# A two-layer decoder on one core: new orders of work for every engine and PSUM bank in both layers

## What was changed

Every engine's list of pieces in A and D is put into another order, and the two tables of bank uses with it. Some pieces also work for a sequence further behind, for example PE's turn of the A probabilities of P00, P01 and P11, which now comes in the next step. POOL's list of A is written out step by step and no longer a loop. Nine waits are added where the new order alone no longer gives one. Two smaller edits: one wait on a chain of DVE's is moved from `cosine_norms` to `cosines`, and the memsets that hold a wait write a column of their own for each kind. No arithmetic is added or dropped.

```diff
-        A_ORDER = [(0, "xT", 1), (4, "O1", -1), (2, "vT", -2), (0, "qk0", 1), (4, "S10", 0), (2, "S11", 0),
-                   (3, "D", -2), (7, "Y", -1), (1, "cT", 0), (5, "v0", 0), (1, "tT", 0), (6, "C", -5), (7, "qk2", 1),
-                   (5, "P00", 0), (4, "P01", 0), (6, "qk3", 1), (1, "tnr", -1), (2, "O0", 0), (3, "qk1", 1), (1, "v1", 0),
-                   (3, "tn", 0), (4, "P10", 0), (5, "P11", 0), (2, "x1T", -1), (0, "L", -3), (6, "S00", 1), (1, "S01", 1),
-                   (3, "x2T", -2)]
+        A_ORDER = [(2, "cT", 0), (0, "P01", -1), (7, "P00", -1), (6, "P11", -1), (4, "S00", 0), (1, "S01", 0),
+                   (7, "qk2", 0), (0, "O0", -1), (6, "x1T", -2), (3, "O1", -1), (7, "S10", 0), (6, "S11", 0),
+                   (0, "vT", -2), (2, "C", -5), (5, "v1", 0), (4, "D", -2), (0, "qk0", 1), (3, "x2T", -3),
+                   (2, "Y", -1), (5, "xT", 2), (1, "L", -3), (3, "qk3", 1), (2, "tT", 0), (0, "qk1", 1), (4, "v0", 0),
+                   (1, "tnr", -1), (6, "P10", 0), (3, "tn", 0)]
...
-        D_ORDER = [(4, "S00", 0), (3, "S01", 0), (1, "qT1", 0), (2, "nT", 1), (7, "PN", -1),
-                   (7, "XP10", -2), (4, "XP11", -2), (0, "XR", -2), (3, "Y", -1), (0, "XO", -2), (6, "S10", 0), (1, "S11", 0),
-                   (4, "q0", 1), (2, "vx", 0), (0, "Z", -2), (1, "q1", 1), (7, "x4T", -1),
-                   (5, "v0", 0), (0, "P00", 0), (6, "P01", 0), (4, "kx", 0), (1, "cT", 1), (2, "qx", -1),
-                   (7, "v1", 0), (3, "O0", 0), (5, "X00", -1), (4, "X01", -1), (3, "C", -3), (7, "X10", -1), (6, "X11", -1),
-                   (5, "x5T", -2), (2, "xT", 2), (0, "P10", 0), (5, "L", -2), (4, "P11", 0), (2, "k1", 2),
-                   (0, "qT0", 1), (4, "O1", 0), (7, "N", 1), (6, "k0", 2), (1, "XP00", -1), (3, "kT0", 1),
-                   (7, "XP01", -1), (5, "kT1", 1)]
+        D_ORDER = [(6, "L", -3), (3, "P11", -1), (0, "kT0", 0), (5, "qT1", 0), (2, "O0", -1), (7, "O1", -1),
+                   (5, "k1", 1), (0, "XP00", -2), (3, "PN", -1), (4, "XP01", -2), (2, "S00", 0), (1, "S01", 0),
+                   (0, "N", 0), (5, "nT", 1), (6, "k0", 1), (7, "kT1", 0), (3, "q1", 1), (6, "q0", 1), (1, "Y", -1),
+                   (7, "XP10", -2), (4, "XP11", -2), (3, "S10", 0), (7, "S11", 0), (6, "XR", -2), (2, "x4T", -1),
+                   (5, "XO", -2), (4, "qx", -1), (2, "v1", 0), (7, "kx", 0), (1, "v0", 0), (4, "X00", -1),
+                   (3, "X01", -1), (7, "Z", -2), (5, "vx", 0), (0, "P01", 0), (7, "P00", 0), (2, "xT", 2),
+                   (4, "cT", 1), (6, "qT0", 1), (5, "X10", -1), (7, "X11", -1), (2, "x5T", -2), (4, "C", -3),
+                   (1, "P10", 0)]
...
             def a_half(h):
-                a_biases(h(0))
...
-            AQ.run(pool, a_half)
+            AQ.run_straight(pool, a_half)
...
+                if w == "q":
+                    pool.wait_ge(r_norm_ready["k"], s.times(1, 1))
+                elif s.start > 0:
+                    pool.wait_ge(r_norm_ready["q"], s.times(1))
...
             def ctx_side(s):
-
+                if s.start >= UNROLL:
+                    read(act, AQ, "D", Seq(s.start - UNROLL, s.reg))
...
             def ctx_norm2(s):
+                if s.start > 0:
+                    dve.wait_ge(t_norm_ready, s.times(1))
...
+                    if s.start > 0:
+                        dve.wait_ge(a_chosen, s.times(SOFTMAX + CHOOSING))
                     nc.vector.memset(dve_waits[:], 0.0)
...
             def x_values(s):
+                if s.start >= UNROLL:
+                    read(dve, DQ, "XO", Seq(s.start - UNROLL, s.reg))
...
+                dve.wait_ge(r_norm_ready["q"], s.times(1, 1))
                 b = read(dve, DQ, "N", s)
...
             def biased(s, g, par):
 
+                if s.start >= 2:
+                    read(dve, DQ, f"XP{g}{par}", Seq(s.start - 2, s.reg))
                 b = read(dve, DQ, f"S{g}{par}", s)
...
                 limit = 10000.0
+                if s.start + 1 < B:
+                    read(dve, DQ, f"P{g}{par}", Seq(s.start + 1, s.reg))
                 b = read(dve, DQ, f"X{g}{par}", s)
```

More of the change, by code:

```diff
@@ L173, in __call__, with last, wait @@
         instruction.then_inc(self.sem, 1)
-        engine.wait_ge(self.sem, s.times(self.per_sequence, self.n))
+        self.wait(engine, s, self.n)
+    def last(self, instruction):
+        self.n = self.n % self.per_sequence + 1
+        instruction.then_inc(self.sem, 1)
+    def wait(self, engine, s, n):
+        engine.wait_ge(self.sem, s.times(self.per_sequence, n))
 def staged(piece):
@@ L213, in build @@
         minus_half = sb("minus_half", 128, 32)
-        wait_here, pool_waits = sb("wait_here", 1, 1), sb("pool_waits", 1, 2 * UNROLL)
+        wait_here, pool_waits = sb("wait_here", 1, 4), sb("pool_waits", 1, 2 * UNROLL)
         eps5, eps6 = sb("eps5", 128, 1), sb("eps6", 128, 1)
@@ L679, in a_half @@
             def a_half(h):
-                a_biases(h(0))
[L681 to L688, removed]
-                a_keep(h(-2))
-                ctx_norm(h(0))
+                a_keep(h(-2))
+                a_normalise_probs(h(1), 1, 0)
+                a_rsqrt(h(0), FRONT)
+                a_normalise_probs(h(1), 0, 1)
+                a_normalise_probs(h(1), 1, 1)
+                a_rsqrt(h(0), MIDDLE)
+                ctx_norm(h(1))
+                a_rsqrt(h(-1), BACK)
                 a_spread_rows(h(-5))
-            AQ.run(pool, a_half)
+                a_biases(h(2))
+                a_normalise_probs(h(2), 0, 0)
+                x1_norm_of_v(h(0))
+            AQ.run_straight(pool, a_half)
             pool.wait_ge(null_n2_ready, 1)
@@ L782, in d_half @@
                 pick(h(3))
+                d_rsqrt(h(-1), MIDDLE)
                 inverse_norms(h(1), "k")
-                d_rsqrt(h(-1), MIDDLE)
+                keep(h(-3))
+                unit_length(h(1), 0)
                 normalise_probs(h(0), 0)
[L786 to L790, removed]
                 inverse_norms(h(1), "q")
                 unit_length(h(1), 2)
+                null_probs(h(0), 0)
+                d_rsqrt(h(-2), BACK)
                 normalise_probs(h(0), 1)
-                keep(h(-2))
                 unit_length(h(1), 3)
+                unit_length(h(1), 1)
+                d_rsqrt(h(2), FRONT)
                 d_rsqrt(h(3), MIXED)
-                null_probs(h(0), 0)
+                x_offset(h(-1))
                 null_probs(h(0), 1)
@@ L947, in a_half @@
             def a_half(h):
[L948 to L967, removed]
+                x1_turned(h(-4))
+                a_o_copy(h(-3))
+                a_exps(h(-2), 0, 0)
+                x1_side(h(-4))
+                a_exps(h(-2), 1, 0)
+                a_exps(h(-2), 0, 1)
+                x2_turned(h(-5))
+                a_qk_copy(h(-1), 0)
+                a_exps(h(-2), 1, 1)
+                ctx_side(h(-2))
+                a_qk_copy(h(-1), 3)
+                a_qk_copy(h(-1), 1)
+                a_v_copy(h(-2))
+                a_p_copy(h(-2), 1)
+                ctx_norm_row(h(-3))
+                a_ctx_turned(h(-1))
+                a_p_copy(h(-2), 0)
+                a_x_turned(h(0))
+                route_exp(h(-5))
+                a_qk_copy(h(-1), 2)
             act.wait_ge(c_weights, 16 * 8)
@@ L1077, in d_half @@
             def d_half(h):
+                v_copy(h(-1))
+                ctx_turned(h(0))
+                q_turned(h(0), 0)
+                x5_turned(h(-3))
+                p_copy(h(-1), 1)
+                d_exps(h(-2), 2, first_four)
+                q_turned(h(0), 1)
+                d_exps(h(-2), 2, last_four)
+                o_copy(h(-1))
                 p_copy(h(-2), 2)
+                raw(h(1), 1)
+                d_exps(h(-2), 3, first_four)
+                normed_turned(h(1))
+                raw(h(1), 0)
                 d_exps(h(-2), 3, last_four)
[L1080 to L1084, removed]
+                raw(h(1), 3)
+                raw(h(1), 2)
                 d_exps(h(0), 0, first_four)
                 guessed_norms(h(1), "k")
+                p_copy(h(-2), 3)
                 d_exps(h(0), 0, last_four)
-                raw(h(1), 2)
-                raw(h(1), 3)
+                x_inverse_turned(h(-2))
                 x4_turned(h(-1))
-                p_copy(h(0), 0)
-                v_copy(h(0))
+                guessed_norms(h(1), "q")
+                x_queries(h(-1))
                 x_keys(h(0))
-                x_queries(h(-1))
-                guessed_norms(h(1), "q")
                 d_exps(h(0), 1, first_four)
                 d_exps(h(0), 1, last_four)
-                x5_turned(h(-2))
                 x_turned(h(2))
[L1100 to L1107, removed]
+                p_copy(h(0), 0)
             DQ.run(act, d_half)
@@ L1209, in cosine_norms @@
                                                           ALU.mult, ALU.max))
-                links_cos(dve, s, nc.vector.reciprocal(cosine[:, 0, :], cosine[:, 0, :]))
```

(207 more changed lines are left out.)

52 lines of the change are left out of this document (1 added, 51 removed).

## What the kernel has to compute

```python
# layer 0, per sequence
q, k, v = split_heads(x @ w_q), split_heads(x @ w_k), split_heads(x @ w_v)
attn = softmax(einsum('bnqd,bnkd->bnqk', q, k) * scale)
o = einsum('bnqk,bnkd->bnqd', attn, v)
y = layernorm(merge(o) @ w_proj + b_proj + x)
...
v, t = x @ Wv.T + bv, ctx @ Wt.T + bt
cosine = (v @ t.T) / maximum(norm(v)[:, None] * norm(t)[None, :], 1e-8)
...
# feed-forward: top 2 of 8 experts for each token
probs = softmax(x @ Wg); vals, idx = top_k(probs, 2)
out = sum over e of combine[:, e] * (gelu(x @ W1[e] + b1[e]) @ W2[e] + b2[e])
```

## Where the time went without the edit

| what | value |
|---|---|
| median of 3 runs | 2012.96 us |
| the runs, lowest to highest | 2012.17 to 2014.56 us |
| profiled execution | 2012.22 us |
| its span | 2010.5 us |
| PE busy | 1647.2 us (82%) |
| DVE busy | 1500.6 us (75%) |
| ACT busy | 1261.0 us (63%) |
| POOL busy | 1127.8 us (56%) |

### Profiler output for the unedited kernel

One profiled execution on the slowest core, in us unless ns is written; L12 is line 12 of the kernel. 1 busy time (PEld: TensorE's weight loads), 2 busy tenths in 40 slices (PEclk: granted clock), 3 DMA queues, 4 the chain that ended last, 5 costly groups with the idle time before them and its releaser, 6 DMA issues.

```text
span 2010.5 us, 48362 instructions
## 1 busy us (share of the span) xinstructions
PE 1647.2 (82%) x13589; PEld 1260.5 (63%) x13590; DVE 1500.6 (75%) x4709; ACT 1261.0 (63%) x4793; POOL 1127.8 (56%) x2242
## 2 busy tenths in 40 slices
PE   3899999999983768888888888888888888488980
PEld 3777777777773735656666666566666666366660
DVE  1578888888886247888888888888888877566667
ACT  2576776666761347878877788788778787322220
POOL 3356666666664054566665666666656544256661
PEclk9999999999996879899999899999999988599995
DMA  4500000000001140000000000000000000011114
GB/s 136 122 10 14 15 15 15 14 12 14 15 12 34 39 144 8 13 10 16 14 9 14 11 13 14 9 14 14 9 14 13 11 8 4 23 45 48 50 45 126
DMA packets 76617, 58.58 MB, mean 29 GB/s; under 512 B 20928, under 2 KB 68192, under 8 KB 76256
## 3 DMA queue, kind: packets, MB, share of 16 engines
q1 hardware_dynamic: 55280, 33.11, 6.1%
q0 software_dynamic: 8448, 17.35, 3.7%
q10 hardware_dynamic: 12784, 6.94, 1.2%
HBM read 35.83 MB, written 19.44 MB: 27 GB/s over the span
## 4 chain that ended last, share of the span: by engine, by line
PE 21%; DVE 15%; POOL 12%; issue 7%; ACT 6%; DMA 1%; POOLq 0%; DVEq 0%; ACTq 0%; SPq 0%
PE bank L1850 7%; POOL probs L749 5%; PE bank L2071 4%; ACT probs L998 4%; PE bank L2271 3%; PE bank L2259 3%; PE bank L2119 2%; DVE neg_top L1510 2%; DVE pT L1140 2%; POOL d_rstd L703 2%; DVE probs L1502 2%; DVE norm L1457 2%; DVE qkT L1140 2%; POOL a_wq L737 1%; POOL a_wv L737 1%
## 5 line engine op out<-in xcount | busy, mean ns | idle before, releaser
L998 ACT ACTIVATE probs<-probs,neg_top 128x130 f32<-128x130 f32 (+1 forms) x1024 | 397.1, 393 | 31.7 <-DVE neg_top L1523 21.6
L1850 PE MATMUL bank<-ident,probs 128*128 128x128 f32 x1624 | 266.8, 296 | 128.0 <-POOL probs L749 52.6
L1850 PEld LDWEIGHTS bank<-ident,probs 128*128 128x128 f32 x1624 | 199.1, 151 | 192.7 <-issue 78.0
L998 ACT ACTIVATION_READ_ACCUMULATOR probs<-probs,neg_top 128x1 f32 x1024 | 195.5, 191 | 0.0
L1140 DVE COPY pT<-bank 128x512 f32<-128x512 f32 (+2 forms) x272 | 154.9, 570 | 48.0 <-PE bank L1850 47.9
L653 POOL TENSOR_TENSOR probs<-probs,inv_sum 128x512 f32<-128x512 f32 x128 | 132.8, 1038 | 83.4 <-DVE inv_sum L1166 83.4
L891 ACT ACTIVATE probs<-bank,neg_top 128x128 f32<-128x128 f32 x512 | 178.4, 367 | 0.4 <-DVE neg_top L1157 0.4
L2071 PE MATMUL bank<-d_wkv,xT 128*128 128x512 f32 x256 | 167.8, 744 | 1.5 <-ACT xT L878 1.5
L749 POOL TENSOR_TENSOR probs<-probs,inv_sum 128x512 f32<-128x512 f32 x128 | 130.5, 1037 | 42.6 <-DVE inv_sum L1535 42.6
L878 ACT ACTIVATE pT<-bank 128x512 f32<-128x512 f32 x192 | 114.9, 598 | 60.9 <-PE bank L1850 60.9
L1157 DVE TENSOR_REDUCE neg_top<-bank 128x4 f32<-128x512 f32 x128 | 86.3, 677 | 79.8 <-PE bank L1911 79.7
(11 more groups left out here) (352 smaller groups left out, 5073.1 us busy)
## 6 DMA issues: line engine op xcount, KB each, us to landing
f_w<-in_L_ffn_W SPq DMA_DIRECT2D x32, 256.0 KB, 5.2
probs<-lists SPq DMA_DIRECT2D x72, 64.5 KB, 1.8
f_w<-results_of ACTq DMA_DIRECT2D x16, 256.0 KB, 3.9
ctx_in<-in_ctx SPq DMA_DIRECT2D x64, 48.0 KB, 1.8
xin<-in_x SPq DMA_DIRECT2D x32, 64.0 KB, 1.8
rows_in<-t_b SPq DMA_DIRECT2D x1, 2048.0 KB, 12.9
xin<-X SPq DMA_DIRECT2D x32, 64.0 KB, 1.9
t_b<-in_L_ffn_b SPq DMA_DIRECT2D x1, 2048.0 KB, 10.3
```

Source lines behind the costliest of these rows:

```text
L998: done = nc.scalar.activation(probs[:, unit % 2, k, first:], sims[:, unit % 2, k, first:], ACT.Exp, bias=neg_top[:, unit, k:k + 1], accum_ ...
L1850: return nc.tensor.transpose(out, src, ident[0:k, 0:k])
```

## A guess before measuring

PE was taken to bound both layers, with gain only from its idle time: 2013 - 12 (layer 0) - 24 (layer 1) + 3 (fill and drain) = 1980 us, 8 times in 10 between 1945 and 2025.

## Measured

The kernel now needs 7.2% less time.

The changed kernel takes 1867.3 us (median of 4 runs, 1866.92 to 1868.52) against 2013.06 us, a ratio of 0.9276 with a 95% interval of 0.926 to 0.9292: 146 us or 7.2% faster.

A forecast was written before the change was run, and what follows sets the result against it.

The forecast's parts named there:

- That PE bounds both stages and only its idle time can be won: Layers 0 and 1: work is only reordered, so gain comes only from PE's idle time, some 34 and 127 us.
- A quarter of three waits in layer 1: Layer 1: PE's waits before turning probabilities, after the nulls' copy and before the queries total 96 us; 24 us won.
- More places between scores and turned probabilities: Layer 1: P00 gets six more places after S00, XP00 five after X00, shrinking PE's 23.9 us wait (in 500 us).
- Layer 0, 12 us: Layer 0: more bank uses from S00 to P00 and an earlier x1T win over a third of 34 us idle, 12 us.
- The longer fill and drain, 3 us: Pipeline ends: depth is hardly changed, and a longer fill and drain costs some 3 us.
- The nine added waits, counted as free: Added waits: they ask for events mostly past when reached, and cost nothing visible in a profile row.
- The way to a slower end: Layer 1: DVE's list stalls, delaying PE 0.8 us per sequence, 26 us; layer 0 gains nothing: 2039 us; slower overall 0.22.

## Afterwards

### Why the prediction was right in its direction and wrong in its size

The main cause of the 146 us is that the new orders of layer 1 shorten TensorE's (PE's) waits and, with them, the time that PE runs at half clock. Layer 1 takes 122 of the 145 us of span, and the kernel with layer 1's new orders alone took 1887.12 us against 2013.56. Over 31 of its steps (a step is one pass through the lists) PE's idle time fell from 137.3 to 77.8 us, by 59 us, and its busy time from 808.0 to 752.7 us, by 55 us, while the granted clock rose from 0.93 to 0.98. About 41 of these 55 us are the clock's by the ratio of the two clocks, an estimate.

**That PE bounds both stages and only its idle time can be won: half right.** PE is still the busiest engine after the change, 300 of 300 us in layer 0 and 275.63 of 300 in layer 1. But the step "work is only reordered, so the gain can come only out of PE's idle time" is the one that failed. It put the change of PE's busy time at nothing, and that was 55 us. In the kernel before, in the step looked at closely, the clock fell to half behind PE's wait of 1.32 us for the second head group's probabilities, and a pair of 512-column matmuls took 1.91 us instead of 1.10. Filling this one wait of the old kernel with ten useless transposes made it 37.6 us faster (1976.01 against 2013.56 us), with the clock at 0.98, the same as in the changed kernel. So this wait cost its length and then a slow stretch, and the clock of 0.93 stood in the row that the prediction rested on. The 37.6 us and the 41 us of the estimate are close; the other 14 us of busy time are not explained by the clock and were not taken apart.

The Trainium skill, page "TensorE: Matmul & The Clock Gate", Part 1, has a gate that passes half of the array's clock pulses when TensorE has been idle and all of them when it has been busy. The traces agree with these two levels, 1.00 ahead of the wait and 0.50 behind it. They also show a wait that mostly does not bring the fall: the changed kernel's wait of 1.4 us comes in each of 11 steps, and the clock fell behind three of them.

**A quarter of three waits in layer 1, 24 us: wrong by more than a factor of two.** PE's idle time there fell by 59 us over 31 steps. All the listed waits of before vanished, and one large new one of 1.4 us per step, for ACT, came. The reason given for taking only a quarter, that DVE and ACT at 85% and 80% had little slack, was no limit at this size: both run at 89% after.

**More places between scores and turned probabilities: real as a mechanism, but read at the wrong turn.** PE's wait for POOL's probabilities was to shrink because P00, of the first head group, gets more places. In the step looked at, PE did not wait for POOL there before the change; it waited 1.32 and 0.29 us at P10 and P11, of the second group. For the first group the way from its scores to PE's turning (transposing) of their probabilities grew from 18 to 24 places of PE's list, and from 12.3 to 15.2 us, still without a wait for POOL. Moving the turn 6 bank uses back up in the changed kernel made it 212 us slower (2078.86 us). Filling the two waits that came with it took 79 us of this back (1999.47 us, clock from 0.82 to 0.99), so here too the clock has a part. So the added places are needed in the new order, where these probabilities come later. For the second group, whose wait it was, the places stayed 22, which the prediction did not see; there the time shrank from 13.9 to 9.7 us, and DVE now takes bias and maxima within 3 us of the scores where it took 8.9. Putting DVE's maxima of this second group three pieces later made the changed kernel 210 us slower (2077.78 us). The orders of different engines hold each other up: either of these small edits costs more than the whole change had won. One count was a little off: from X00 to XP00 the new table has six more places (15 to 21), not five.

**Layer 0, 12 us: right mechanism, too small.** It brought 20 to 21 us. PE's idle time there went to nothing and not down by a third, which by itself would be the whole 34 us. But PE's busy time per matmul record rose by 2%, from 0.109 (329.03 / 3021) to 0.111 us (300.00 / 2701) at a clock of 1.00; over the 560 us that is some 11 us, an estimate. The reason for it stays open. Two readings of the tables were off: from S00 to the first turn there are nine more places (16 to 25), not about twelve, and x1T stands nearer to vT than before (4 places, it was 7). The wait of the second group's scores for ACT's copy of vT went with the banks: before, S11 took bank 2 three uses behind vT; in the new table vT has bank 0 and S11 bank 6.

**The longer fill and drain, 3 us: about right, in layer 0.** ACT's copies of the turned input run from 29.8 to 574.9 us before and from 30.8 to 550.7 us after, which is 25.2 us less, but layer 1's first key norm comes only 20.9 us earlier, so some 4 us are lost at the two ends. Behind layer 1's last query norm no cost showed: that part got 2.4 us shorter. The nine added waits, counted as free, were not tested by themselves.

**The way to a slower end** (DVE's list stalls in order and hands it on to PE) did not come in this order, but it is real: with DVE's maxima of the second group three pieces later, ACT stood 4.14 us for them and PE then 1.49 and 2.45 us. It was priced at 0.8 us per sequence, and there it cost 6.3 us per step, the clock included (0.85 in layer 1).

What stays open: which of the moved pieces took away the 59 us of waits, and when a wait of this length brings the clock down. Only two neighbours of the new order were tried, and one single move in the old one. That the direction was right says little for the sum: it had 33 us where 146 were measured, 24 for layer 1's waits (59 measured), 12 for layer 0 (21) and nothing for PE's busy time in layer 1 (55).

### What to carry to other kernels

Where the granted clock of a bounding TensorE is below 1.00 in a stretch, look at narrow windows over several steps to see behind which waits it falls, and price those at their length plus the slow matmuls behind them. Waits of the same length can differ: one of 1.4 us in the changed kernel had the clock fall behind it in three steps of eleven. To find whether it matters, fill the wait with repeats of the matmul ahead of it: here that gave 37.6 us. In a pipeline of engines with fixed orders, a single move shows little of what a joint order can do: moving one pair of pieces in the old order cost 11 us although it removed the waits that it aimed at, while all lists together won 146 us.

### What was not expected of the hardware

Useless work made a kernel faster: ten more transposes per step, 1.1 us of PE work in a wait of 1.32 us, took the clock in layer 1 from 0.93 to 0.98 and the time from 2013.56 to 1976.01 us. In the other direction, in one step of the kernel whose first turn was moved 6 bank uses up, PE's waits of 1.63, 1.15, 0.35 and 0.15 us within 8 us were followed by some 10 us at a granted clock of 0.50, in which the same 16 matmuls took 2.08 us instead of 1.16; other steps fell the same way without the wait of 1.63 us. Filling the two longer waits gave 79 us back (2078.86 to 1999.47 us). And a wait of 1.4 us in the changed kernel left the clock at 1.00 in eight steps of eleven.
